# Attention and mixture-of-experts layer: sums over keys taken by half chunk, and the routing steps moved up

**Trace summary.** The page is one execution under the profiler, slowest core; times in us unless marked ns, Lnnn a source line. Parts: engine busy times, 40 slices in busy tenths (PEclk is TensorE's granted clock), DMA queues, the critical chain, the costliest instruction groups (busy, mean ns, idle before and its releaser), DMA issues.

```text
span 594.4 us, 12401 instructions
## 1 busy us (share of the span) xinstructions
PE 499.9 (84%) x3011; PEld 389.4 (66%) x3011; DVE 435.2 (73%) x2081; ACT 357.4 (60%) x868; POOL 354.3 (60%) x450
## 2 busy tenths in 40 slices
PE   8999999999999999999982679979898097887720
PEld 6777777777877777777761268867676076765520
DVE  4879788788887788877876168866774288888960
ACT  3757986567665676656732127757565077777730
POOL 1011157576565765767777754777777246767775
PEclk9999999999999999999996759989989688889855
DMA  5800000011000110011001564554331145455310
GB/s 185 260 9 1 1 23 25 29 38 36 19 25 32 38 34 18 29 34 38 32 29 36 156 151 121 154 143 131 102 100 35 50 126 139 140 144 147 97 43 0
DMA packets 54676, 43.83 MB, mean 74 GB/s; under 512 B 10825, under 2 KB 48409, under 8 KB 54608
## 3 DMA queue, kind: packets, MB, share of 16 engines
q1 hardware_dynamic: 44240, 25.44, 16.2%
q0 software_dynamic: 9216, 17.07, 8.8%
q10 hardware_dynamic: 1152, 0.54, 0.4%
HBM read 22.73 MB, written 22.35 MB: 76 GB/s over the span
## 4 chain that ended last, share of the span: by engine, by line
PE 52%; DVE 11%; issue 10%; SPq 8%; POOL 8%; DMA 5%; ACT 4%; POOLq 0%; ACTq 0%; DVEq 0%
PE value_sum L599 9%; PE turned L579 9%; POOL partial_rows L486 5%; PE scores L499 5%; PE scores L501 4%; PE scores L500 4%; SPq L353 4%; SPq L346 3%; DMA partial_rows<-row_out,row_in 3%; PE work L608 2%; PE value_sum L501 2%; PE value_sum L499 2%; PE value_sum L500 2%; PE scores L738 2%; DVE raw_max L1018 2%
## 5 line engine op out<-in xcount | busy, mean ns | idle before, releaser
L446 POOL DMA_INDIRECT routed_rows<-x,place x128 | 125.5, 981 | 46.8 <-issue 33.7
L486 POOL DMA_INDIRECT out_dram<-row_out,row_in x80 | 78.6, 982 | 45.1 <-issue 23.9
L486 POOL DMA_INDIRECT partial_rows<-row_out,row_in x80 | 78.6, 983 | 35.0 <-issue 21.1
L1018 DVE TENSOR_REDUCE raw_max<-scores 128x1 f32<-128x1024 f32 x64 | 78.2, 1221 | 15.4 <-PE scores L501 14.7
L920 ACT ACTIVATE actT<-turned,g_cols 128x128 f32<-128x128 f32 x160 | 60.3, 457 | 29.4 <-PE turned L752 26.7
L802 ACT ACTIVATE probs<-scores,minus_max 128x1024 f32<-128x1024 f32 x64 | 72.1, 1127 | 9.5 <-DVE minus_max L1020 9.5
L579 PE MATMUL turned<-ident,probs 128*128 128x128 f32 x512 | 67.1, 274 | 2.7 <-ACT probs L802 2.5
L579 PEld LDWEIGHTS turned<-ident,probs 128*128 128x128 f32 x512 | 58.2, 141 | 10.0 <-ACT probs L802 5.0
L813 ACT COPY pT<-turned 128x512 f32<-128x512 f32 x64 | 37.4, 585 | 45.0 <-PE turned L579 45.0
L910 ACT ACTIVATE normed<-scores,row_rstd 128x128 f32<-128x128 f32 x160 | 45.5, 371 | 29.1 <-DVE row_rstd L1285 29.0
L599 PE MATMUL value_sum<-pT,x_tok 128*128 128x512 f32 x128 | 60.2, 594 | 0.0
(11 more groups left out here) (225 smaller groups left out, 1154.7 us busy)
## 6 DMA issues: line engine op xcount, KB each, us to landing
row_in<-routed_rows SPq DMA_DIRECT2D x160, 66.0 KB
partial_in<-partial_rows SPq DMA_DIRECT2D x80, 64.0 KB
x_tok<-in_L_attn_x_dram SPq DMA_DIRECT2D x8, 512.0 KB, 4.2
routed_rows<-x,place POOLq DMA_INDIRECT x128, 2.3
routed_rows<-pad_row SPq DMA_DIRECT2D x24, 66.0 KB
partial_rows<-row_out,row_in POOLq DMA_INDIRECT x80
out_dram<-row_out,row_in POOLq DMA_INDIRECT x80
partial_rows<-pad_row SPq DMA_DIRECT2D x16, 64.0 KB
```

The costliest lines, as they stand in the source:

```text
L446: pool.indirect_dma_start(routed[s], bass.IndirectOffsetOnAxis(ap=place[rows_buffer(C)][:, t, s:s + 1], axis=0), x1[rows_buffer(C)][:, t, ...
L486: pool.indirect_dma_start(target, bass.IndirectOffsetOnAxis(ap=index, axis=0), row_out[g % OUT_BUFFERS][:, t, :], None, bounds_check=size ...
L1018: then(dve.tensor_reduce(raw_max[:, b:b + 1], scores[b][:], AX.XY, ALU.max, negate=True))
```

**Starting point.**

| | before |
|---|---|
| median of 3 runs | 596.99 us |
| profiled execution, its own time | 596.16 us |
| its span | 594.4 us |
| TensorE busy | 499.9 us (84%) |
| VectorE busy | 435.2 us (73%) |
| ScalarE busy | 357.4 us (60%) |
| GpSimd busy | 354.3 us (60%) |
| mean granted clock of TensorE | 0.916 of full |

**Computes.**

```python
q, k, v = x @ w_q.T + b_q, x @ w_k.T + b_k, x @ w_v.T + b_v
attn = softmax(q @ k.T * D**-0.5)
x1 = layernorm(x + (attn @ v) @ w_out.T + b_out)
probs = softmax(x1 @ Wr + br)
topk_w, topk_idx = top_k(probs, 2);  topk_w /= sum(topk_w)
h = gelu(layernorm(x1 @ W1[e] + b1[e], g1[e], be1[e]))     # e: the two picked experts
y = sum over the two of topk_w * (h @ W2[e] + b2[e])
out = layernorm(x1 + y)
```

**Patch.**

`weigh` takes a half of the chunk's query columns (256) and a half of the keys. The first column half of chunk C is summed in steps 2 and 3 of C itself, the second half in steps 0 and 1 of C+1. `attend` and the rows for C are made in steps 0 and 2 of C+1, ranking and places in step 1 of C+2, one chunk earlier than before; the four steps of value setup go into the first two tiles; `summed` has two buffers; GpSimd's order follows. In the last step the sums stand ahead of the turn. The second half of the last chunk's sum is put into `turned`.

```diff
+        def sum_bank(C, a):
+            return turned[:, 0, 0:HW] if C == A and a == 1 else value_sum[:, a * HW:(a + 1) * HW]
@@ GpSimd
-            residual(1)
-            for C in range(B):
-                if C % 2 == 0:
-                    low_inputs(C // 2 + 1)
-                scale(C)
+            for C in range(CHUNKS):
                 if C:
-                    addresses(C - 1)
-                    scatter(C - 1, 0)
-                if 1 <= C < B - 1:
-                    scatter(C - 1, 1)
-                residual(C + 2)
-            scatter(B - 2, 1, range(0, 1))
-            scale(B)
-            addresses(B - 1)
-            scatter(B - 1, 0)
+                    if C % 2 == 0:
+                        low_inputs(C // 2)
+                    residual(C)
+                if C >= 2:
+                    addresses(C - 2)
+                    scatter(C - 2, 0)
+                if C:
+                    scale(C - 1)
+                if C >= 2:
+                    scatter(C - 2, 1)
             scale(A)
-            addresses(B)
-            scatter(B, 0)
-            addresses(A)
-            scatter(A, 0)
-            scatter(B - 2, 1, range(1, CHUNK))
-            for C in (B - 1, B, A):
+            for C in (B, A):
+                addresses(C)
+                scatter(C, 0)
+            for C in (B, A):
                 scatter(C, 1)
@@ TensorE
-            def weigh(C, r):
+            def weigh(C, a, h):
                 n, c = C // 2, C % 2
...
-                for k in (2 * r, 2 * r + 1):
-                    h, i = k // KH, k % KH
-                    ends = dict(start=(k == 0), stop=(k == KT - 1))
+                for i in range(KH):
+                    ends = dict(start=(h == 0 and i == 0), stop=(h == 1 and i == KH - 1))
                     if h:
-                        mm = three_passes(value_sum[:], x_hi[n % 2][:, i, :], x_lo[n % 2][:, i, :],
-                                          pT[c][h][:, i, :], pT_lo[c][:, i, :], **ends)
+                        mm = three_passes(dst, x_hi[n % 2][:, i, :], x_lo[n % 2][:, i, :],
+                                          pT[c][h][:, i, cols], pT_lo[c][:, i, cols], **ends)
                     else:
-                        mm = pe.matmul(value_sum[:], x_tok[n][:, k, :], pT[c][h][:, i, :], **ends)
+                        mm = pe.matmul(dst, x_tok[n][:, i, :], pT[c][h][:, i, cols], **ends)
...
+            def sum_step(C, r):
+                if r >= 2:
+                    weigh(C, 0, r - 2)
+                elif C:
+                    weigh(C - 1, 1, r)
...
+                    if n == 0 and j < 2:
+                        values_setup(2 * j)
                     if projecting:
                         project_step(n + 1, j, C)
-                    turn(s)
-                    if C >= 1:
-                        weigh(C - 1, r)
+                    if last:
+                        sum_step(C, r)
+                        turn(s)
+                    else:
+                        turn(s)
+                        sum_step(C, r)
                     route_step(n, j, C, projecting)
-                    if n == 0 and j < 4:
-                        values_setup(j)
+                    if n == 0 and j < 2:
+                        values_setup(2 * j + 1)
@@ TensorE, behind the last tile
-            pe.wait_ge(rank_taken, B - 1)
-            attend(B, 0)
-            attend(B, 1)
-            weigh(A, 0)
-            weigh(A, 1)
-            rank_picks(B - 1)
-            weigh(A, 2)
-            weigh(A, 3)
             attend(A, 0)
+            weigh(A, 1, 0)
+            weigh(A, 1, 1)
+            rank_picks(B)
             attend(A, 1)
-            pe.wait_ge(rank_taken, B)
-            rank_picks(B)
@@ ScalarE
-            def copy_values(C):
-                act.wait_ge(values_ready, C + 1)
-                wait(act, attn_ready, 2 * C)
-                act.copy(attnT[:], value_sum[:]).then_inc(attnT_copied, 1)
+            def copy_values(C, a):
+                act.wait_ge(values_ready, 2 * C + a + 1)
+                wait(act, attn_ready, 2 * C + a - 1)
+                act.copy(attnT[:, a * HW:(a + 1) * HW], sum_bank(C, a)).then_inc(attnT_copied, 1)
@@ VectorE
             def route_step(C, r):
-                if r < 2 and C >= 2:
-                    attention_rows(C - 2, r)
-                if r == 2 and C >= 3:
-                    place_rows(C - 3)
-                if r == 3 and C >= 2:
+                if r == 0 and C >= 2:
                     pick_experts(C - 2)
+                if r % 2 == 0 and C:
+                    attention_rows(C - 1, r // 2)
+                if r == 1 and C >= 2:
+                    place_rows(C - 2)
```

More of the change, by code:

```diff
@@ L52, in post_ln_moe_layer @@
     CW = CHUNK * P
+    HALF = CHUNK // 2
+    HW = HALF * P
     KT = S // P
@@ L163, in post_ln_moe_layer @@
             x_res = [sb1(f"x_res{i}", [P, CHUNK, DE]) for i in range(2)]
-            summed = sb1("summed", [P, CHUNK, DE])
+            summed = [sb1(f"summed{i}", [P, CHUNK, DE]) for i in range(2)]
             logits = sb1("logits", [P, CHUNK, E + 8])
@@ L246, in post_ln_moe_layer @@
         B, A = CHUNKS - 2, CHUNKS - 1
+        def sum_bank(C, a):
+            return turned[:, 0, 0:HW] if C == A and a == 1 else value_sum[:, a * HW:(a + 1) * HW]
         def out_bank(C, a):
[L249 to L253, removed]
+            return scores[a][:, 0, :] if C == A else work[:]
         def rank_bank(C):
-            return scores[0][:, 1, :] if C in (B - 1, B) else work[:]
+            return scores[0][:, 1, :] if C == B else work[:]
         def rows_buffer(C):
@@ L399, in scale @@
                 wait(pool, mask_ready, C)
-                pool.tensor_tensor(logits[:, :, 0:E], summed[:, :, D:DE],
+                pool.tensor_tensor(logits[:, :, 0:E], summed[c][:, :, D:DE],
                                    rstd[:, c, :].rearrange("p (t a) -> p t a", a=1).to_broadcast([P, CHUNK, E]),
@@ L581, in turn @@
                     mm.then_inc(turned_ready, 1)
-            def weigh(C, r):
+            def weigh(C, a, h):
                 n, c = C // 2, C % 2
-                if r == 0:
-                    for h in range(2):
-                        pe.wait_ge(pT_ready[h], CHUNK * (C + 1))
-                    pe.wait_ge(x_lo_ready, n + 1)
-                    if C == 0:
-                        pe.wait_ge(setup_dve, SETUP_DVE)
-                    wait(pe, attnT_copied, C)
-                for k in (2 * r, 2 * r + 1):
-                    h, i = k // KH, k % KH
-                    ends = dict(start=(k == 0), stop=(k == KT - 1))
+                dst, cols = sum_bank(C, a), slice(a * HW, (a + 1) * HW)
+                pe.wait_ge(pT_ready[h], CHUNK * C + HALF * (a + 1))
+                if h == 0:
+                    if C == 0 and a == 0:
+                        pe.wait_ge(setup_dve, SETUP_DVE)
+                    if C < A or a == 0:
+                        wait(pe, attnT_copied, 2 * C + a)
+                else:
+                    pe.wait_ge(x_lo_ready, n + 1)
+                for i in range(KH):
+                    ends = dict(start=(h == 0 and i == 0), stop=(h == 1 and i == KH - 1))
                     if h:
-                        mm = three_passes(value_sum[:], x_hi[n % 2][:, i, :], x_lo[n % 2][:, i, :],
-                                          pT[c][h][:, i, :], pT_lo[c][:, i, :], **ends)
-                    else:
-                        mm = pe.matmul(value_sum[:], x_tok[n][:, k, :], pT[c][h][:, i, :], **ends)
-                if r == 3:
+                        mm = three_passes(dst, x_hi[n % 2][:, i, :], x_lo[n % 2][:, i, :],
+                                          pT[c][h][:, i, cols], pT_lo[c][:, i, cols], **ends)
+                    else:
+                        mm = pe.matmul(dst, x_tok[n][:, i, :], pT[c][h][:, i, cols], **ends)
+                if h:
                     mm.then_inc(values_ready, 1)
@@ L604, in attend @@
                 bank = out_bank(C, a)
-                pe.wait_ge(attnT_copied, C + 1)
+                pe.wait_ge(attnT_copied, 2 * C + a + 1)
                 for i in range(2):
@@ L634, in project_step @@
                 if j in (1, 5):
-                    wait(pe, attn_taken, 2 * (C - 2) + 1)
+                    wait(pe, attn_taken, 2 * (C - 1) + 1)
                 elif j in (2, 6):
-                    wait(pe, attn_taken, 2 * (C - 2) + 2)
+                    wait(pe, rank_taken, C - 1)
                 else:
-                    wait(pe, rank_taken, C - 2)
+                    wait(pe, attn_taken, 2 * C)
                 project(n, i)
@@ L643, in route_step @@
                 r = j % CHUNK
-                if r == 3 or C < 2:
+                if r == 3 or C < 1:
                     return
@@ L648, in route_step @@
                 elif r == 0:
-                    wait(pe, rank_taken, C - 3)
-                else:
-                    wait(pe, attn_taken, 2 * (C - 2) + r)
-                if r < 2 and C >= 2:
```

(72 more changed lines are left out.)

**Effect.** The kernel now needs 3.5% more time.

The changed kernel takes 616.85 us (median of 4 runs, 614.9 to 621.69) against 596.65 us for the kernel before (median of 4 runs here): a ratio of 1.0354, 95% interval 1.0297 to 1.0411. The prediction was 598.8 us with a range of 592 to 604.5 us.

What follows compares the result with a forecast made beforehand. The prediction took TensorE to bound the kernel up to 300 us. From 597.0 us it added 4.5 for the cut and 1 for the value setup, less 3.4 at the end: 599.1, stated as 598.8 us, range 592 to 604.5 us.

Steps and rivals of the forecast that it cites:

- TensorE bounds the attention stage: Up to 300 us: TensorE busy 99.53 of 100 us, VectorE 81, GpSimd 68; work moved earlier lengthens that step.
- The cut into 256 columns: Sums over keys, each 512-column sum made as two of 256: costs 3 to 8 us in all, taken as 4.5 us.
- The 0.016 us: Rounded 512-column product's time beyond streaming; if paid per product, 12 more a chunk cost 0.2 us, 3 us in 16 chunks.
- The floor of 0.137 us: Time of a 144-column product; if 256 columns can't go below it, 0.5 us a chunk, 8 us in all.
- The value setup squeezed into two steps: Value setup at the start of the attention stage: costs 1 us more.
- The gain of 3.4 us at the end: Behind the last turned tile: less waiting, half the copy, output product and rows bring the last chunk's scale 3.4 us earlier.
- this part unchanged: From the last chunk's scale to the last first-slot scatter: GpSimd's 14 us stay.
- No change: Whole kernel: 598.8 us as the likeliest case, chance 0.41 for the same, against faster 0.24 and slower 0.35.

**Why the prediction was wrong.**

**The main cause, which the prediction did not have: GpSimd's residual held up VectorE, and VectorE held up TensorE.** The new GpSimd order puts the residual (1.28 + 0.31 us) at the moment when VectorE makes a subtraction with both inputs in SBUF (the routing logits less their maximum, 72 elements a partition). That subtraction took 0.22 us in the kernel before and 1.79 to 1.84 us here in five chunks, 2.94 us in a sixth. Behind it stand the expert picks and the attention rows that empty the one bank of TensorE's next projection, so TensorE waited 1.83 to 1.88 us five times and 3.96 us once: 13.3 us in all. With the residual alone moved behind the scale, the kernel took 605.82 us instead of 616.85: 11.0 of the 20.2 us, or 9.8 with each kernel against its own runs of the kernel before. With the residual's large operation done twice it took 635.69 us, the subtraction 3.03 us and the wait 3.07 us. So about half of the loss is shown to come from this; the other half is only read from the traces, below. The Trainium skill, "SBUF — State Buffer", section "Who interferes with whom", says that a VectorE instruction with two SBUF inputs contends with a GpSimd instruction that reads SBUF, and that one with at most one SBUF input outside the 2-port modes does not. The traces agree: 0.22 us became 1.83 beside the residual, while the subtraction that makes `pT_lo`, with one input in PSUM, kept its 0.69 us beside the same residual in the kernel before.

**The step that failed: TensorE bounds the attention stage, so moved work costs only its own time.** The prediction read 81 us of VectorE and 68 of GpSimd in 100 us beside 99.53 of TensorE, and its sum had no term for a wait of TensorE on either. Inside the stage 15.7 us of waits appeared. The busy times were averages: within one step the new chain picks, rows, next projection was short enough without the hold-up (with the residual moved, TensorE waited only 0.3 us for it in the later batches) and 1.8 us too long with it. With only rows and picks swapped on VectorE the kernel took 617.11 us, no gain, because the held-up engine was then late for the ranking instead (2.1 us once a batch). So it is not the order alone.

**The cut into 256 columns, forecast at 3 to 8 us and taken at 4.5: wrong, it costs nothing measurable in the total.** With the cut alone the kernel before took 594.68 us against 595.41; a batch in the trace was 0.2 us longer. The 0.016 us that a rounded 512-column product needs beyond its streaming is not a price per product: 256 columns start 0.118 us apart, half of 0.229 within 0.004, so the price per product is 2 x 0.118 - 0.229 = 0.007 us. The floor of 0.137 us for a narrow product was misread: it came from eight 144-column products of which the second starts 0.227 us behind the first and the other six 0.122 to 0.123 us apart. The Trainium skill, "TensorE: Matmul & The Clock Gate", section "Back-to-back issue gap", gives N / 2.4 + 2.5 ns for an isolated product at full clock, which makes an estimate of 0.109 us for 256 columns. The trace agrees that the price per product is small, and is 0.009 us above this estimate.

**The value setup squeezed into two steps, forecast at 1 us: little of it showed where it stood.** TensorE stood idle for 0.35 us between 20 and 40 us, against 0.14 in the kernel before. The first batch did lose time, but later, where the rows of chunk 0 now meet two weight sums of 2.28 us on VectorE: TensorE waited 2.26 us at 53 us (3.11 us in the kernel with the residual moved, with 1.3 us more at 60 us). That these sums are the reason was read from the timeline; moving them earlier ran into the arrival of the weights (a wait of 4.73 us) and took 609.82 us, so it is not shown.

**The gain of 3.4 us at the end: right in size up to the last chunk's scale, but nearly half of it was given back.** The last chunk's scale comes 8.7 us after the last turned tile's start instead of 17.4. Of the 8.7 us gained there, 6.0 are only work that now lies ahead of that tile (3.1 us of half a sum, 1.4 of the last quarter of the sum before it, about 1.1 of output products, 0.4 of a ranking). A wait of 1.07 us in front of the tile is gone as well, so 3.8 us are won. Of these 0.8 came from a place that the forecast did not have: a scatter on GpSimd stands directly in front of this scale (here the last of four second-slot scatters), and the scale started behind the statistics it needs by 1.27 us (318.08 to 319.35 us) in the kernel before and by 0.48 us (338.00 to 338.48) here. But from this scale to the start of the last first-slot scatter's landing it took 14.7 us instead of 13.1, where the forecast had this part unchanged: behind one scatter GpSimd paused for 1.93 us instead of 0.3. The chain of waits of the kernel after has it:

```profile
338.48 1.05 POOL rstd L396
...
341.61 1.08 POOL routed_rows L448
342.69 1.93 issue
344.61 0.97 POOL routed_rows L448
```

The same pause of 1.93 us stands in the kernel with the residual moved. What caused it was not tried.

**How the 27.8 us by which the last tile is later add up.** This is read from the two timelines and partly rounded. Waits of 2.26 + 3.96 + 9.3 + 0.2 = 15.7 us (the last term is what TensorE's idle time between 20 and 40 us grew by); work moved ahead of it 6.0 us; three stretches at the lower clock, about 4 us together by the same steps without them (one of them 7.26 - 5.71 = 1.55 us); some 0.75 us in each of five batches, of which the cut is 0.2 us and the rest mostly waits too short to be listed, 3.7 us; less the 1.07 us wait that is gone and 0.5 us of an earlier start. That makes 27.8. The end then gives 7.0 us back (33.4 us from the last turn to the first fetch before, 26.4 after), which leaves 20.8 us at the first fetch (335.37 us before, 356.17 after); the expert stage was 2.1 us shorter in this execution. With the residual moved, some 9 us stay: 5.7 us of waits in the first two and a half batches and about 0.9 us a batch (0.2 of it the cut, 0.3 the wait in front of the projection), against a gain at the end that the moved work uses up. So the kernel with the residual moved, at 605.82 us, is still above the forecast range of 592 to 604.5 us, and no run here shows the cause of this rest.

**The direction.** No change was called likeliest, slower had 0.35. Moving work to an earlier step of a stage in which TensorE is 99.5% busy could not gain more than the waits of the end, some 4 us, while every new wait of another engine counts in full and once a batch. The first half of this was in the prediction, the second was not.

**What to carry to other kernels.**

When a change reorders GpSimd, lay its operations that read SBUF beside VectorE's operations with two SBUF inputs, step by step: a small one of them (0.22 us) lasted 2.94 us beside a row of GpSimd's operations, and the profile shows that as busy time, not as a wait. Look at the maximum of a group's duration, not the mean alone. And where one bank passes between a full engine and others, the chain of small operations in between must fit into the step, not into the average of the stage.

**What the runs showed of the hardware.**

- A VectorE operation of 0.22 us stayed held up over GpSimd operations that followed each other directly: 2.94 us beside 1.28 + 1.27 + 0.31 us. It did not get in between the first two, and ended about 0.15 us into the third. In the changed kernel it is shown as one long busy operation that starts 0.3 to 0.5 us ahead of GpSimd's.
- A second operation of 0.22 us with both inputs in SBUF took 1.14 to 1.18 us beside GpSimd's residual, and 2.35 to 2.42 us with the residual's large operation done twice.
- Rounded fp32r products of 256 columns cost half of those of 512: 0.118 us against 0.229 us between starts.
- Of five nearly equal TensorE waits of 1.83 to 1.88 us in one execution, four left the clock at full speed; behind the one that ended at 243.47 us the granted clock was 0.57 over the next stretch of 4 us, with products at 1.2 GHz for most of it. It cost 1.55 us (7.26 us from turn to turn instead of 5.71). Busy time by stretch of the kernel after:

```profile
243.00:244.00 1.00, 0.53 (x2) 0.48 (x3) 1.00 (x3) 0.00 (x0) 0.00 (x0) 1.00 0.00 0
244.00:248.00 4.00, 4.00 (x21) 3.84 (x20) 2.36 (x6) 3.12 (x6) 0.00 (x0) 0.57 0.00 0
248.00:252.00 4.00, 4.00 (x34) 3.70 (x33) 2.82 (x10) 0.37 (x1) 1.34 (x3) 1.00 0.00 0
```
